# Adjacency of a two-layer graph attention kernel: two neighbouring tiles in one transfer

**Profile.** How to read it: one execution, slowest core, us unless ns; L and a number is a source line. 1 busy time by engine, 2 the same in 40 slices (tenths; PEclk the granted TensorE clock), 3 DMA queues, 4 the chain that set the end, 5 groups by cost and what they waited for, 6 DMA issues and landing times.

```text
span 704.7 us, 14761 instructions
## 1 busy us (share of the span) xinstructions
PE 688.6 (98%) x5113; PEld 503.5 (71%) x5113; DVE 632.1 (90%) x1293; ACT 510.1 (72%) x832; POOL 478.1 (68%) x806
## 2 busy tenths in 40 slices
PE   8799999999999999999999999999999999999996
PEld 7476677777677777767777677777767777776775
DVE  5899898999999998999999899899999999888887
ACT  4677688777776788877776878877777677777662
POOL 3646776777766767667667676676766666767676
PEclk9999999999999999999999999999999999999999
DMA  8696689789999889899999997998999986566464
GB/s 326 217 219 135 146 218 235 172 179 204 225 204 225 186 184 229 172 211 190 221 212 194 205 204 193 229 174 179 221 206 205 205 191 134 120 138 133 106 150 120
DMA packets 351298, 134.15 MB, mean 190 GB/s; under 512 B 325492, under 2 KB 342904, under 8 KB 351224
## 3 DMA queue, kind: packets, MB, share of 16 engines
q1 hardware_dynamic: 349936, 131.63, 83.6%
q10 hardware_dynamic: 1128, 1.05, 0.4%
q0 software_dynamic: 160, 0.52, 0.2%
HBM read 43.52 MB, written 8.39 MB: 74 GB/s over the span
## 4 chain that ended last, share of the span: by engine, by line
PE 88%; DVE 5%; issue 3%; POOL 2%; ACT 2%; POOLq 0%; DVEq 0%; ACTq 0%
PE proj_ps L1091 22%; PE ctx_ps L1231 14%; PE ctx_ps L1230 14%; PE ctx_ps L1229 14%; PE scores_ps L1187 7%; PE scores_ps L1188 7%; PE scores_ps L1190 7%; DVE masked_scores L965 1%; PE ctx_ps L1091 1%; DVE halves L981 1%; POOL nodes L644 1%; ACT probs_ps L753 1%; PE scores_ps L1237 0%; POOL centred L641 0%; POOL normed L638 0%
## 5 line engine op out<-in xcount | busy, mean ns | idle before, releaser
L1229 PE MATMUL ctx_ps<-z,landing 128*128 128x256 f16 x1024 | 279.3, 273 | 0.2 <-DVE y L1009 0.2
L1230 PE MATMUL ctx_ps<-z,landing 128*128 128x256 f16 x1024 | 279.2, 273 | 0.0
L1231 PE MATMUL ctx_ps<-z,landing 128*128 128x256 f16 x1024 | 279.2, 273 | 0.0
L965 DVE CUSTOM_DVE_ANT_0 masked_scores<-scores_ps,penalty 128x1024 f32<-128x1024 f32 x128 | 155.9, 1218 | 29.6 <-PE scores_ps L1190 27.5
L753 ACT ACTIVATE probs_ps<-masked_scores,exp_bias,minus_scale 128x1024 f32<-128x1024 f32 x127 | 153.5, 1208 | 4.2
L981 DVE SCALAR_TENSOR_TENSOR halves<-probs_ps,halves 128x1024 f16<-128x1024 f32 x127 | 154.8, 1219 | 0.0
L773 ACT ACTIVATE halves<-probs_ps 128x1024 f16<-128x1024 f32 x127 | 128.7, 1013 | 2.2
L630 POOL TENSOR_TENSOR var_eps<-moments,eps 128x1 f32<-128x1 f32 x124 | 28.2, 227 | 149.5 <-DVE moments L1032 149.5
L1229 PEld LDWEIGHTS ctx_ps<-z,landing 128*128 128x128 f16 x1024 | 100.0, 98 | 19.0 <-DVE y L1009 0.7
L1230 PEld LDWEIGHTS ctx_ps<-z,landing 128*128 128x128 f16 x1024 | 100.0, 98 | 18.2
L1231 PEld LDWEIGHTS ctx_ps<-z,landing 128*128 128x128 f16 x1024 | 100.0, 98 | 11.8
(11 more groups left out here) (137 smaller groups left out, 1034.7 us busy)
## 6 DMA issues: line engine op xcount, KB each, us to landing
adj_in<-in_adj SPq DMA_DIRECT2D x56, 512.0 KB, 4.6
nodes<-in_x SPq DMA_DIRECT2D x32, 256.0 KB, 3.4
out<-nodes SPq DMA_DIRECT2D x31, 256.0 KB, 2.8
nodes<-in_adj SPq DMA_DIRECT2D x8, 512.0 KB, 8.3
landing<-halves SPq DMA_TRANSPOSE x127, 3.8
xT<-x_halves SPq DMA_TRANSPOSE x56, 3.9
landing<-in_L_gnn_Wc ACTq DMA_DIRECT2D x2, 256.0 KB, 8.4
landing<-in_L_gnn_Wq ACTq DMA_DIRECT2D x2, 128.0 KB, 5.8
```

The source lines that it names most:

```text
L965: nc.vector.tensor_tensor_reduce(out=masked_scores[:, :], in0=scores_ps[:, :], in1=penalty[s % 2][:, t, :], scale=-1.0 / SCALE, scalar=3e3 ...
L1229: nc.tensor.matmul(ps, high, zz[:, i, 0, :], start=i == 0, stop=False)
L1230: nc.tensor.matmul(ps, high, zz[:, i, 1, :], start=False, stop=False)
L1231: done = nc.tensor.matmul(ps, low, zz[:, i, 0, :], start=False, stop=i == TILES - 1)
```

**Old kernel.**

| what | value |
|---|---|
| time, median of 3 runs | 707.39 us (704.95 to 707.4) |
| time of the profiled execution | 706.49 us |
| its span in the trace | 704.7 us |
| granted TensorE clock, mean | 0.997 of full |
| TensorE busy | 688.6 us (98%) |
| VectorE busy | 632.1 us (90%) |
| ScalarE busy | 510.1 us (72%) |
| GpSimd busy | 478.1 us (68%) |
| DMA moved | 134.15 MB, mean 190 GB/s |

**Computes.**

```python
B, N, E, FF, L = (8, 1024, 256, 128, 2)
mask = rel_edges == 0                                  # int32 [8, 1024, 1024]
for k in range(L):
    q = jnp.einsum('bnd,fd->bnf', x, Wq[k]) + bq[k]
    kk = jnp.einsum('bnd,fd->bnf', x, Wk[k]) + bk[k]
    scores = jnp.einsum('bof,bif->boi', q, kk) / SCALE
    scores = jnp.where(mask, -10000000000.0, scores)
    attn = jax.nn.softmax(scores, axis=2)
    attn = jnp.where(mask, 0.0, attn)
    ctx = jnp.einsum('boi,bid->bod', attn, x)
    ctx = jnp.einsum('bnd,ed->bne', ctx, Wc[k])
    x = layer_norm(x + ctx, ln_g[k], ln_b[k])
return x
```

**Change tried.** From the second pair of graphs on, the tiles 2m and 2m+1 of the adjacency are brought in by one transfer of 1 MB into two neighbouring buffers of the ring. It is issued in the step in which tile 2m was loaded, and waits until tile 2m-3 (before: 2m-4) has been turned into its penalty. The arrival of both is told by the semaphore of the even buffer. The eight tiles of the first graph, and of the second, are still loaded by single transfers.

```diff
+    adj_v2 = adj.rearrange("g (t a p) i -> g t p a i", a=2, p=P)
...
             if p == 0:
                 r, loads = n % FIRST_ADJ, n // FIRST_ADJ + 1
             else:
-                r, loads = n % ADJ_RING, 2 + 4 * (p - 1) + n // ADJ_RING + 1
+                r, loads = n // 2 * 2 % ADJ_RING, 2 + 4 * (p - 1) + n // ADJ_RING + 1
             wait_ge(adj_arrived[r], 16 * loads)
+            r = n % (FIRST_ADJ if p == 0 else ADJ_RING)
             engine.tensor_scalar(penalty[n // TILES][:, n % TILES, :], adj_slot[r], 0.0, PENALTY,
                                  ALU.is_equal, ALU.mult).then_inc(made, 1)
...
-                for n in range(2 * TILES):
+                for n in range(0, 2 * TILES, 2):
                     if load_at(n) != g:
                         continue
                     if n >= ADJ_RING:
-                        sp.wait_ge(penalties, penalties_with(p + 1, n - ADJ_RING))
+                        sp.wait_ge(penalties, penalties_with(p + 1, n + 1 - ADJ_RING))
                     elif p > 0:
-                        sp.wait_ge(penalties, penalties_with(p, n + 2 * TILES - ADJ_RING))
+                        sp.wait_ge(penalties, penalties_with(p, n + 1 + 2 * TILES - ADJ_RING))
                     else:
                         sp.wait_ge(early_penalties, EARLY)
                         sp.wait_ge(penalties, 2 * TILES - EARLY)
                     r = n % ADJ_RING
-                    sp.dma_start(adj_slot[r], adj_v[2 * (p + 1) + n // TILES, n % TILES]).then_inc(adj_arrived[r], 16)
+                    sp.dma_start(adj_in[:, r:r + 2, :],
+                                 adj_v2[2 * (p + 1) + n // TILES, n % TILES // 2]).then_inc(adj_arrived[r], 16)
```

**After the run.** New time over old: 1.0019, so close to no change.

| | before | after |
|---|---|---|
| median | 706.41 us (704.9 to 708.61, 20 runs) | 707.7 us (706.31 to 709.15, 20 runs) |
| ratio to before | 1 | 1.0019, 95% interval 1.0011 to 1.0027 |
| span of the profiled execution | 704.7 us | 705.3 us |

The change makes the kernel 1.3 us slower: a fifth of a per cent, but clear of the measurement's uncertainty. The page of the profile after shows what moved. Its lines are: busy time of each engine; the DMA queue; the shares of the chain of work that ended last; one group of matmuls (behind the bar busy us, mean ns, and the idle time just before with what ended it); and the issues of adjacency (number, KB each, median us to landing).

What follows compares the result with a forecast made beforehand. The prediction took TensorE to bound the kernel where the change acts, with SyncE's saved issues off the path. Its sum was 0 gained and 0 to 1 us lost, giving 707 us, range 704.5 to 710.

Steps and rivals of the forecast that it cites:

- TensorE bounds it, so fewer issues bring nothing: From the second pair on TensorE is always busy; removing 24 of 48 issues, about 14 us of SyncE's queue, saves 0.
- The waits for a penalty of the same step are hidden: At tiles 6, 10 and 14 SyncE's new wait ends some 4 us before the next half row it would await.
- 3.8 + 4.6 = 8.4 us still fits: A transpose behind a 1 MB load lands within 8.4 us, before its product begins 9.2 us after the issue.
- The 3.8 us: Median landing of a transpose, taken as the transpose's own time behind a load of adjacency.
- The 9.7 us that stood as the largest landing: Slowest transpose landing read before the change, cited as the slow tail that large transfers might meet.
- The 4.6 us more: A 0.5 MB load lands in 4.6 us, so 1 MB holds the queue up to 4.6 us more, an estimate.
- The 9.2 us of slack: Time from a transpose's issue at 151.30 to the products needing it two steps on, near 160.5.
- The prediction's way to slower: 24 large transfers meet slow transposes, each stopping TensorE about 0.5 us: 12 us in all, 719 us; slower given 0.11.

**Why the prediction was wrong.**

The prediction was 707 us, no change, with 0 to 1 us lost. The time, 707.7 us, lies in its range; but the kernel is slower by 1.3 us, clear of noise (ratio 1.0019, 1.0011 to 1.0027), and the prediction's sum had said that the transposes stay in time.

**The main cause.** In the profile after, three of the DMA transposes of the attention weights, issued some 3 us behind a 1 MB transfer of adjacency that landed late (after 7.7 to 9.2 us), landed 8.7 to 9.5 us after their own issue, and so missed the product that needs them, due 8.5 us after the issue. TensorE, which is otherwise busy without a break there, stopped for 0.70, 0.33 and 1.16 us. With only the tiles 6 with 7 and 8 with 9 of each pair joined (6 transfers of 24) the kernel took 708.48 us against 706.33, a ratio of 1.0031 (1.0019 to 1.0042), with stops at two of the three places; with these left single and the other 18 joined it took 706.58 us, 1.0005 (0.9996 to 1.0014), with none. With all 24 transfers bringing only the left half of their columns it took 706.25 us, 0.9997 (0.9988 to 1.0007), with none.

**TensorE bounds it, so fewer issues bring nothing: right.** The 24 issues saved were SyncE's, which waited for VectorE's halves 219.1 us before and 232.5 us after. The kernel with half the bytes in each transfer has the 24 issues fewer and no stops, and gained nothing that shows, 706.25 us against 706.33.

**The waits for a penalty of the same step are hidden: right.** Two transfers of one tile each, in the same steps behind the same waits, took 706.29 us, ratio 1.0003 (0.9993 to 1.0013). The transfers with half the columns have the same waits, and cost nothing that shows either.

**The step that failed: "3.8 + 4.6 = 8.4 us still fits" in 9.2 us.** The transpose's own landing was put at 3.8 us, up to 4.6 us were added for another 0.5 MB ahead of it, and the product was put 9.2 us behind the issue. The mechanism was named; the first term and the slack were mis-sized.
- The 3.8 us is the median landing of all transposes, and only those behind a load of adjacency matter. At tiles 23, 59 and 91 the transposes took 6.3, 5.3 and 5.7 us already before. The landings should have been read at these places. The 9.7 us that stood as the largest landing lay outside the stretch of the change: between 100 and 600 us the largest was 6.3.
- The 4.6 us more was given as the most that another 0.5 MB adds, and it was not exceeded: at these tiles the landing rose by 2.7, 3.4 and 3.8 us, to 9.0, 8.7 and 9.5.
- The 9.2 us of slack was read in a step without a transpose of x ahead (tile 22: 9.04 us by the starts). At tiles 23, 59 and 91 such a transpose goes first, the one of the weights is issued later in its step, and 8.5 us are left.

So 6.3 + 2.7, 5.3 + 3.4 and 5.7 + 3.8 us stand against 8.5 and say stop, where 8.4 against 9.2 said fit. Better readings of the trace before would still not have named the three places: at tiles 55 and 87 the transposes took 6.2 and 6.3 us before, also with 8.5 us to the product, but rose by only 1.7 and 1.9 us and were in time. What a large transfer adds differs from place to place, and no row before shows it. The prediction's way to slower had the mechanism and gave too much, 24 stops of 0.5 us for 719 us: only three transposes came too late. That 707 us came within 0.7 us of the time is luck: it started from the median of three runs, 707.39 us, where 20 runs of the kernel before have 706.41, and that difference of 1.0 us covers most of the loss.

**What the bytes explain, and what they don't.** Bytes are needed for the loss (half of them, and it is gone), but 1 MB in two transfers of one tile each moves the slowest transpose only to 7.7 us after its issue, and costs nothing that shows (706.29 us). One transfer with both tiles moves it to 9.5. Moving the large transfers to ScalarE's queue left the transpose of tile 23 at 8.6 us after its issue, and the kernel at 707.08 us, 1.0015 (1.0003 to 1.0027): a queue of its own doesn't keep them out of the way there. The Trainium skill says so too (DMA: Bandwidth & Descriptors, "Issuing engines are not separate DMA queues"): transfers from any engine end up on the same 16 DMA engines and interleave. The trace agrees at tile 23, with an issue of 5.09 us against 5.45; at tiles 59 and 91 the same move shortened the landings from 8.7 and 9.5 us to 6.5 and 6.1.

**Open.** Why one transfer of two tiles drains later than two of one tile each. In the records of the DMA packets the 256 pieces of such a pair took up to 7.2 us from the first to the last, in two transfers 5.1 at most, with the same 159 ns for the median piece; one difference is the order of rows, but the cut by partitions that was to test it slowed the pieces themselves. Timing is another: at tile 91 the pieces of the two transfers began only 3.0 us after the first issue and were through in 2.7 us, while those of the one transfer began after 1.7 us and took 7.0, so what they met in the DMA engines may differ too. The cause stays open. Nor do the stops of one profile give the measured ratio exactly: 2.2 us there against 1.3 us by the medians of the kernel after, 1.3 us against 2.2 with the two pairs joined. The start of the first tile, which scatters by up to 2.5 us, lies between them.

**What to carry to other kernels.**

Joining transfers saves issues, and that is worth nothing where, as here, the issuing engine has time to spare; what it costs is a longer burst on the DMA engines, which transfers with a deadline then meet. To judge it, take the landing and the deadline of the very transfer that follows the enlarged one, not the median of its kind: three of 127 transposes, with 2.2 to 3.2 us to spare before, decided here. Even then what the burst adds (1.7 to 3.8 us at five such places) has to be measured. Of the three ways tried to bring two tiles in the same step, two transfers of one whole tile over all 128 partitions disturbed least.

**What the runs showed of the hardware.**

- A transpose behind a large load isn't merely late, it holds SyncE: its issue took 4.4 to 6.6 us at the six slowest places after (median 1.6). At tiles 23, 59 and 91 it ended 0.8 us after the load had landed; at 16 of the 24 large loads the first weights' transpose that was issued before the landing ended its issue 0.6 to 1.0 us after it, at the other eight up to 0.5 us ahead of it. With the load in ScalarE's queue the issue at the three tiles ended 0.9 to 1.0 us after the landing, having taken 5.1, 4.5 and 4.1 us instead of 5.45, 6.6 and 6.6. The transposes of x issued between such a load and the weights' transpose weren't held: 1.2 to 1.6 us each at the three tiles.
- 1 MB at once isn't one price: as one transfer with two rows for each partition it lands after 6.1 us by the median, and after 9.2 at the worst; as two transfers of one tile each after 5.2 us by the median of the single loads and 6.5 at the worst (between 100 and 600 us).
- A transfer that covers only partitions 0 to 63 (or 64 to 127) had pieces of 4 KB that took 308 ns, against 159 over all 128, and the kernel took 709.84 us against 706.33. The Trainium skill gives a reason (SBUF — State Buffer, "Door 1: The DMA port swizzle"): 64 neighbouring partitions of one half reach only 8 of the 16 ports. The trace agrees, with the factor of 1.9 in the time of a piece.
